# The seam between token mixing and attention, put in another order

**Profile.** How to read it: one execution, slowest core, us unless ns; L and a number is a source line. 1 busy time by engine, 2 the same in 40 slices (tenths; PEclk the granted TensorE clock), 3 DMA queues, 4 the chain that set the end, 5 groups by cost and what they waited for, 6 DMA issues and landing times.

```text
span 836.2 us, 18057 instructions
## 1 busy us (share of the span) xinstructions
PE 734.3 (88%) x6488; PEld 588.1 (70%) x6488; DVE 636.6 (76%) x2096; ACT 385.3 (46%) x763; POOL 357.5 (43%) x617
## 2 busy tenths in 40 slices
PE   2379999967689999999999999988899999999994
PEld 1268888857466677676666767755488898888894
DVE  6948898977799998999999998877256656566552
ACT  4723454343166655555556555543633333333320
POOL 3457999975065543444455443333512210222200
PEclk9789999987599999999999999998899999999998
DMA  7422222103323333222233333310000000000000
GB/s 249 138 57 57 74 66 64 39 23 109 102 83 93 93 95 86 81 80 72 65 89 94 94 87 81 88 37 2 2 1 27 26 26 26 2 26 26 26 27 25
DMA packets 49427, 53.02 MB, mean 63 GB/s; under 512 B 6050, under 2 KB 46906, under 8 KB 49338
## 3 DMA queue, kind: packets, MB, share of 16 engines
q1 hardware_dynamic: 49337, 51.87, 21.7%
HBM read 17.78 MB, written 5.24 MB: 28 GB/s over the span
## 4 chain that ended last, share of the span: by engine, by line
PE 43%; DVE 33%; POOL 12%; issue 7%; ACT 3%; DMA 1%; DVEq 0%; SPq 0%; POOLq 0%; ACTq 0%
DVE psum L1123 16%; PE psum L109 12%; PE psum L111 11%; PE psum L110 11%; DVE nmax L1123 4%; POOL y_lo L756 2%; POOL xtb L741 2%; PE psum L1222 2%; DVE ff_g_hi L1570 2%; POOL zg L745 2%; DVE parts L935 1%; DVE ct_lo L1108 1%; DVE fold_dn L371 1%; POOL x_lo L534 1%; ACT parts L916 1%
## 5 line engine op out<-in xcount | busy, mean ns | idle before, releaser
L1411 POOL TENSOR_SCALAR_AFFINE_SELECT prob<-prob 128x256 f32<-128x256 f32 x256 | 112.7, 445 | 64.9 <-ACT prob L1019 60.7
L1019 ACT ACTIVATE prob<-psum 128x448 f32<-128x448 f32 x256 | 118.5, 549 | 19.8 <-PE psum L1325 19.0
L1544 ACT ACTIVATE ff_g<-psum,b_gelu 128x512 f32<-128x512 f32 x72 | 49.7, 690 | 130.6 <-PE psum L111 129.5
L1570 DVE TENSOR_SCALAR ff_g_hi<-ff_g 128x512 fp32r<-128x512 f32 x72 | 44.6, 619 | 79.1 <-ACT ff_g L1544 79.0
L1123 DVE CUSTOM_DVE_ANT_0 psum<-psum,mask_m 128x256 f32<-128x256 f32 x256 | 102.8, 463 | 0.4 <-PE psum L1289 0.3
L109 PE MATMUL psum<-w_dn_hi,ff_g_hi 128*128 128x256 f32 x288 | 81.5, 283 | 8.6 <-DVE ff_g_lo L1572 8.6
L110 PE MATMUL psum<-w_dn_lo,ff_g_hi 128*128 128x256 f32 x288 | 80.4, 279 | 0.0
L111 PE MATMUL psum<-w_dn_hi,ff_g_lo 128*128 128x256 f32 x288 | 80.2, 279 | 0.0
L1123 DVE DVE_READ_ACCUMULATOR2_ANT nmax<- 128x1 f32 x512 | 71.8, 140 | 0.0
L866 POOL TENSOR_SCALAR xt_hi<-xt_txt_hi 128x64 fp32r<-128x64 f32 x16 | 10.1, 629 | 138.6 <-PE psum L111 138.6
L1123 DVE CUSTOM_DVE_ANT_0 psum<-psum,mask_q 128x128 f32<-128x128 f32 x256 | 67.1, 324 | 1.5
(11 more groups left out here) (225 smaller groups left out, 2168.6 us busy)
## 6 DMA issues: line engine op xcount, KB each, us to landing
q_st<-parts SPq DMA_DIRECT2D x96, 144.0 KB, 3.1
k_st<-parts SPq DMA_DIRECT2D x96, 144.0 KB, 2.6
x_raw<-in_x SPq DMA_DIRECT2D x16, 256.0 KB, 2.6
xt_raw<-in_xt SPq DMA_DIRECT2D x16, 256.0 KB, 2.7
out_h<-ff_out SPq DMA_DIRECT2D x16, 256.0 KB, 2.5
v_rep<-v_txt_dram SPq DMA_DIRECT2D x16, 128.0 KB
fold_up<-in_w_exp SPq DMA_DIRECT2D x1, 1028.0 KB, 10.3
fold_dn<-in_w_con SPq DMA_DIRECT2D x1, 1024.0 KB, 5.7
```

What stands on the lines that cost most here:

```text
L1019: act.activation(prob[:, i % HSLOTS], k.psum[:, SCORE_BANKS[i % 3], 0:W_KT1 + S], ACT.Exp).then_inc(s["exp_done"], 1)
L1411: pool.affine_select(out=v, in_=v, compare_op=ALU.is_ge, fill=0.0, base=0, pattern=[[0, 2], [1, P]], channel_multiplier=-1).then_inc(s["se ...
L1544: act.activation(g[:, c % 2], k.psum[:, UB[c % 2]], ACT.Gelu, bias=k.b_gelu[:, c:c + 1]).then_inc(s["g_ready"], 1)
L1570: dve.tensor_scalar(g_hi[:, c % 2], g[:, c % 2], 1.0, None, ALU.mult).then_inc(s["g_hi"], 1)
```

**Starting point.**

| what | before |
|---|---|
| median of three runs | 836.4 us |
| profiled execution, its own time | 837.97 us |
| its span | 836.2 us |
| TensorE busy | 734.3 us (88%) |
| VectorE busy | 636.6 us (76%) |
| ScalarE busy | 385.3 us (46%) |
| GpSimd busy | 357.5 us (43%) |
| 172 to 194 us: TensorE, VectorE, GpSimd busy; granted clock | 11.82, 17.62, 16.09 of 22 us; 0.72 |
| 194 to 208 us: the same | 12.25, 8.84, 5.08 of 14 us; 0.83 |
| 208 to 222 us: the same | 6.33, 13.83, 1.66 of 14 us; 0.66 |
| 222 to 235 us: the same | 11.11, 7.43, 2.93 of 13 us; 0.71 |
| 235 to 600 us: the same | 341.95, 316.57, 168.34 of 365 us; 0.99 |

**Task.**

```python
h = token_mix(x)                       # 16 batches, 256 tokens of 256 features: q, k, v; exp weights; division; out_w; residual; layernorm
h = concatenate([h, txt], axis=1)      # 32 text tokens behind each batch: 288 tokens
h = h + attention(layernorm(h))        # 16 heads of 16 features, causal, softmax
h = h + ffn(layernorm(h))              # butterfly weights, 1024 hidden units, gelu
```

**Modification.** In mixing's last steps VectorE makes the last division ahead of the residual of the batch before, and ScalarE normalises batch 1 earlier and rounds its turned form in mixing; GpSimd's special place for one batch's moments goes. The masks and head selectors are set at the very start, the ones beside the values at mixing's end. The text products are cut in two and stand between the first groups of maxima, with the bias product behind the third group. On GpSimd the moments of a batch come ahead of the text values. SyncE's program is not touched.

```diff
--- before.py
+++ after.py
@@ -344,6 +344,7 @@
         dve.memset(k.ones[:].bitcast(F32), 1.0)
         dve.memset(k.half_neg[:], -0.5).then_inc(k.zeroed, 1)
 
+        k.attend_masks(dve)
         dve.wait_ge(coef_in, 32)
         for n, (x, i, s) in enumerate(steps):
             if n == 1:
@@ -588,14 +589,16 @@
                 act.activation(eq[:], bank(QB), ACT.Exp, bias=k.nb_q[:], scale=-1.0).then_inc(k.eq_ready, 1)
             if turn.is_step(BATCH + 2):
                 k.attend_first["round_xt"](act)
-                for x in range(2):
-                    k.attend_first["leave_high"](act, x)
+                k.attend_second["normalise"](act)
+                k.attend_first["leave_high"](act, 0)
             if b := turn.batch(3):
                 act.wait_ge(k.y_ready, b.n + 1)
                 wait_since(act, s["out_ps"], b.n)
                 act.activation(y_hi[:], y[:], ACT.Copy).then_inc(s["y_hi_ready"], 1)
+            if turn.is_step(BATCH + 2):
+                k.attend_first["leave_high"](act, 1)
             if turn.is_step(BATCH + 3):
-                k.attend_second["normalise"](act)
+                k.attend_second["round_xt"](act)
         run_steps(step, BATCH, 5)
 
     def vector(dve):
@@ -637,12 +640,14 @@
                 dve.tensor_tensor(k.xt_txt[1][:], k.psum[:, TXTB:TXTB + 2], k.xt_txt[0][:].bitcast(F32),
                                   ALU.subtract).then_inc(k.xt_txt_lo, 1)
                 k.attend_second["stats"](dve)
-                residual(turn.batch(4))
+                k.attend_ones(dve)
                 k.attend_first["rest_xt"](dve)
                 quotient(turn.batch(3))
+                residual(turn.batch(4))
                 return
             if turn.is_step(BATCH + 3):
                 k.attend_first["split"](dve)
+                k.attend_second["rest_xt"](dve)
             if b := turn.batch(3):
                 quotient(b)
             if b := turn.batch(4):
@@ -748,13 +753,11 @@
                                    ALU.add).then_inc(k.h_ready, 1)
             if (b := turn.batch(0)) and not starts(b):
                 rest_x(pool, b)
-            if turn.is_step(BATCH + 2):
-                moments1(turn.batch(4))
             if b := turn.batch(3):
                 pool.wait_ge(s["y_hi_ready"], b.n + 1)
                 wait_since(pool, s["out_ps"], b.n)
                 pool.tensor_tensor(y_lo[:], y[:], y_hi[:].bitcast(F32), ALU.subtract).then_inc(s["y_lo_ready"], 1)
-            if (b := turn.batch(4)) and not turn.is_step(BATCH + 2):
+            if b := turn.batch(4):
                 moments1(b)
         run_steps(step, BATCH, 5)
 
@@ -814,6 +817,29 @@
 
     turned_maxima = k.psum[0:NPARTS * NH, 3, 0:S]
 
+    def set_masks(dve):
+
+        dve.wait_ge(k.tri_copied, 5)
+        dve.memset(mask_m1[:, 0:P], 0.0)
+        dve.tensor_copy(mask_m1[:, P:L], k.mask_q[:, 0:P])
+        dve.memset(mask_mt[:, 0:L], 0.0)
+        dve.tensor_copy(mask_mt[:, L:S], k.mask_txt[:]).then_inc(s["masks_set"], 1)
+        dve.memset(own_head[:], 0.0).then_inc(s["head_set"], 1)
+        dve.wait_ge(s["head_set"], 1)
+        dve.wait_ge(k.mask_steps, 4)
+        for j in range(4):
+            dve.memset(own_head[LT * j:LT * j + LT, j:j + 1], 1.0).then_inc(s["head_set"], 1)
+            dve.tensor_copy(fold_txt[LT * j:LT * j + LT], k.ident_bf[LT * j:LT * j + LT, LT * j:LT * j + LT]).then_inc(s["head_set"], 1)
+        dve.memset(ones_row[:], 1.0).then_inc(s["ones_set"], 1)
+
+    def set_ones(dve):
+
+        for i in range(2):
+            dve.memset(v_aug[i][:, :, :, HD:], 1.0).then_inc(s["ones_set"], 1)
+        dve.tensor_copy(b_v_wide, k.b_v[:].unsqueeze(2).broadcast_to([P, 2, P])).then_inc(s["b_wide"], 1)
+
+    k.attend_masks, k.attend_ones = set_masks, set_ones
+
     def stats(dve, b):
 
         dve.wait_ge(k.h_ready, b.n + 1)
@@ -1030,13 +1056,8 @@
                            ACT.Copy).then_inc(s["v_ready"], 1)
 
         def step(turn):
-            if (own_b := turn.batch(1)) and not starts(own_b):
+            if (own_b := turn.batch(1)) and own_b.n > 1:
                 round_xt(act, own_b)
-            if turn.is_step(2):
-                guard_mix(act)
-                act.wait_ge(s["v_txt_ps"], 1)
-                act.activation(v_txt.rearrange("p t d -> p (t d)"), k.psum[:, 6:8].rearrange("p b c -> p (b c)"),
-                               ACT.Copy).then_inc(s["v_txt_out"], 1)
             if own_b and not starts(own_b):
                 leave_high(act, own_b, 0)
                 leave_high(act, own_b, 1)
@@ -1050,6 +1071,11 @@
                 k.feed_first["round_xt"](act)
             if b := turn.batch(2):
                 leave_v(b)
+            if turn.is_step(2):
+                guard_mix(act)
+                act.wait_ge(s["v_txt_ps"], 1)
+                act.activation(v_txt.rearrange("p t d -> p (t d)"), k.psum[:, 6:8].rearrange("p b c -> p (b c)"),
+                               ACT.Copy).then_inc(s["v_txt_out"], 1)
             probs_b, next_b = turn.batch(3), turn.batch(0)
             for g in range(GROUPS):
                 if probs_b:
@@ -1063,23 +1089,6 @@
         run_steps(step, BATCH, 4)
 
     def vector(dve):
-        dve.memset(ones_row[:], 1.0).then_inc(s["ones_set"], 1)
-        for i in range(2):
-            dve.memset(v_aug[i][:, :, :, HD:], 1.0).then_inc(s["ones_set"], 1)
-        dve.tensor_copy(b_v_wide, k.b_v[:].unsqueeze(2).broadcast_to([P, 2, P])).then_inc(s["b_wide"], 1)
-        dve.wait_ge(k.tri_copied, 5)
-        dve.memset(mask_m1[:, 0:P], 0.0)
-        dve.tensor_copy(mask_m1[:, P:L], k.mask_q[:, 0:P])
-        dve.memset(mask_mt[:, 0:L], 0.0)
-        dve.tensor_copy(mask_mt[:, L:S], k.mask_txt[:]).then_inc(s["masks_set"], 1)
-        dve.wait_ge(s["masks_set"], 1)
-        dve.memset(own_head[:], 0.0).then_inc(s["head_set"], 1)
-        dve.wait_ge(s["head_set"], 1)
-        dve.wait_ge(k.mask_steps, 4)
-        for j in range(4):
-            dve.memset(own_head[LT * j:LT * j + LT, j:j + 1], 1.0).then_inc(s["head_set"], 1)
-            dve.tensor_copy(fold_txt[LT * j:LT * j + LT], k.ident_bf[LT * j:LT * j + LT, LT * j:LT * j + LT]).then_inc(s["head_set"], 1)
-
         def normalise_ctx(b):
 
             dve.wait_ge(s["o1_ps"], b.n + 1)
@@ -1142,6 +1151,7 @@
         def split_maxima(b):
             n = b.n
             if n == 0:
+                dve.wait_ge(s["masks_set"], 1)
                 dve.wait_ge(s["head_set"], 9)
             dve.wait_ge(s["mt_max"], n * GROUPS + GROUPS)
             wait_since(dve, s["mp_ready"], n)
@@ -1166,10 +1176,7 @@
 
         def step(turn):
             own_b, max_b, probs_b, out_b = (turn.batch(lag) for lag in (1, 2, 3, 4))
-            if turn.is_step(2):
-                dve.wait_ge(s["b_ps"], 1)
-                dve.tensor_tensor(k.rows[:, ATT_BO], k.rows[:, ATT_BO], k.psum[:, 5, 0:D], ALU.add).then_inc(s["b_out"], 1)
-            if own_b and not starts(own_b):
+            if own_b and own_b.n > 1:
                 rest_xt(dve, own_b)
             if probs_b:
                 leave_mrow(probs_b)
@@ -1195,6 +1202,9 @@
             if probs_b:
                 limit_txt(probs_b)
             for g in range(GROUPS):
+                if starts(max_b) and g == 3:
+                    dve.wait_ge(s["b_ps"], 1)
+                    dve.tensor_tensor(k.rows[:, ATT_BO], k.rows[:, ATT_BO], k.psum[:, 5, 0:D], ALU.add).then_inc(s["b_out"], 1)
                 if max_b:
                     maxima(max_b, g)
                 if own_b and not starts(own_b) and g < 2:
@@ -1231,8 +1241,6 @@
 
         def project_v(b):
             xt = (xt_hi[b.parity], xt_lo[b.parity])
-            if starts(b):
-                pe.wait_ge(s["v_txt_out"], 1)
             wait_since(pe, s["ctx_u_done"], (b.n - 1) * GROUPS)
             for t in range(2):
                 for a in range(2):
@@ -1240,14 +1248,18 @@
                                          [v[:, 2, a] for v in k.w_att], start=a == 0, stop=a == 1)
             last.then_inc(s["v_ps"], 1)
 
-        def project_all_txt():
-
-            for i in range(4):
+        def project_all_txt(tiles):
+
+            pe.wait_ge(s["v_ready"], 1)
+            for i in tiles:
                 for a in range(2):
                     last = split_product(pe, k.psum[:, 6 + i // 2, D * (i % 2):D * (i % 2) + D],
                                          [v[:, a, P * i:P * i + P] for v in k.xt_txt],
                                          [v[:, 2, a] for v in k.w_att], start=a == 0, stop=a == 1)
-            last.then_inc(s["v_txt_ps"], 1)
+            if 3 in tiles:
+                last.then_inc(s["v_txt_ps"], 1)
+
+        def project_b_v():
 
             pe.wait_ge(s["b_wide"], 1)
             for i, (a, w) in enumerate(itertools.product(range(2), k.w_att)):
@@ -1351,7 +1363,6 @@
             if turn.is_step(2):
                 pe.wait_ge(k.y_ready, BATCH)
                 pe.wait_ge(k.h1_ready, BATCH)
-                project_all_txt()
```

(8 more changed lines are left out.)

**Predicted.** A chain of hand-overs was taken to bound the seam, VectorE's maxima attention after it. Of 7.5 us gained, about 3.2 remain after the later text store: 836.4 - 3.2 = 833.2 us, range 829.0 to 836.2.

**Effect.** About level: a run takes 0.48% more time than it did.

The changed kernel took 840.63 us (median of 6 runs, 840.47 to 841.19), the kernel before 837.05 us (836.15 to 837.96) beside it: ratio 1.0048, 95% interval 1.0038 to 1.0058. It is slower by about 3.6 us; 833.2 us had been forecast. The profiled execution of the changed kernel has a span of 839.5 us, 3.3 us more than before.

A forecast was written before the change was run, and what follows sets the result against it.

The forecast's parts named there:

- The reordered seam brings the first score products to about 200 us: Seam between mixing and attention: the first score products would start at about 200 instead of 207.44.
- 0.5 and 8.1 us had been counted: Before batch 1's projection: about 0.5 us survives from the earlier last division; 8.1 us of text products goes.
- about 1 us had been counted for the low clock: Seam, TensorE: about 1 us taken off the 8.1 us for a TensorE at the low clock.
- The store leaves at about 207.9 and the stacks land at about 226: SyncE's queue: text store at about 207.9 instead of 201.78; batch 1's stacks issued by 223.3, landed at about 226.
- About 3 us then remain at batch 1's maxima: ScalarE's departure of batch 2 starts about 1.2 us earlier, its second half about 3; of 7.5 us about 3.2 remain.
- From the first maxima on, VectorE sets the pace, so whatever reaches them earlier is kept to the end: Attention from its first maxima: VectorE's maxima set the pace, so the remaining 3.2 us or so is kept.
- the sum: Seam gains of 7.5 us, less what the later text store gives back, leave about 3.2 us.
- the forecast gain: Whole kernel: 3.2 us, from 836.4 to 833.2 us; faster was given 0.74.
- The strongest way to a loss is a queue that lands the stacks 4 us later still, 838 us: SyncE's queue: stacks landing near 230 us start batch 1's maxima later than before, 838 us; slower was given 0.07.

**Why the prediction was wrong.**

The main cause of the 3.6 us: the store of the text values was moved 6.6 us later, and SyncE's queue, whose program was not touched, has batch 1's twelve stack transfers behind that store. ScalarE cannot overwrite the buffer that these transfers read until they have landed, and TensorE waits behind ScalarE. With the transfers put ahead of the store and all else as changed, the kernel took 830.09 us instead of 840.63. In the traces the change was 6.76 us ahead at batch 0's first maxima; 5.57 us of that were lost before batch 1's, and 3.85 us more in the step from batch 1's to batch 2's.

- *The reordered seam brings the first score products to about 200 us.* Right: 200.69, against 207.44 before, though two terms were off, in opposite directions. Batch 1's projection started 9.34 us earlier (192.61 instead of 201.95), where 0.5 and 8.1 us had been counted. From there to the first score products it took 8.08 us instead of 5.49, most of it at a granted clock of 0.50, where about 1 us had been counted for the low clock.
- *The store leaves at about 207.9 and the stacks land at about 226.* Nearly right: the store left at 208.40 and ScalarE was released at 227.33. The store itself was the mis-sized part; 4.34 us went by until the load behind it was issued (208.40 to 212.74), where it had been 2.93 us (the last section says what moved meanwhile). The Trainium skill, "DMA: Bandwidth & Descriptors", section "Anatomy of one DMA — SWDGE (gpsimd) path", which describes transfers issued by GpSimd, says that the DMA engines wait on no semaphore and that any such wait happens on the issuing sequencer; the trace agrees for SyncE, which issues nothing in those 4.34 us.
- *About 3 us then remain at batch 1's maxima.* Too large: 1.19 us remained. 1.3 us is the later landing. The rest is VectorE's work on q and k of batch 2, which comes ahead of those maxima: it used to subtract the first half (228.13) while ScalarE still waited for the second, and now does both halves one behind the other from 228.25 to 230.54.
- *From the first maxima on, VectorE sets the pace, so whatever reaches them earlier is kept to the end.* This is the step that failed. While the stacks were awaited TensorE had nothing to do for 5.43 us, and it came back at 0.50 of its clock for 12 us. In that step it, not VectorE, set the pace: VectorE's maxima waited 1.62 and 1.32 us for its scores, where they had hardly waited before (0.3 us in the whole execution). The step from batch 1's first maxima to batch 2's took 27.71 us instead of 23.86. The loss of 3.85 us was no term of the sum, and it alone is larger than the forecast gain. The Trainium skill, "TensorE: Matmul & The Clock Gate", section "What's actually happening", says that the array's clock has two states and that recent activity chooses between them; the trace agrees, 1.00 before the idle time and 0.50 after it. Filling the wait with 48 needless matmuls held the clock at 1.00, cut the step to 24.03 us and the time to 837.31 us.
- *The strongest way to a loss is a queue that lands the stacks 4 us later still, 838 us.* The right queue, but the landing was only 1.3 us late; the loss came from what idles behind it.
- What is left of the sum: from 1.19 us ahead at batch 1, less 3.85, attention is 2.66 us behind. Another 0.6 us came at the seam to the feed-forward, where the granted clock of the changed kernel was 0.57 from 604 to 608 us and 1.00 before in the same place of the program (601.3 to 605.3). Together 3.25, the difference of the spans being 3.3. That the second seam follows from the first is not shown. With the wait filled by the 48 needless matmuls the clock held at the first seam, and yet it was 0.60 from 600 to 604 us at the second.

The early constants cost nothing: they run on VectorE from 5.63 to 7.52 us, and the first fold starts at 8.20 instead of 8.15.

**What to carry to other kernels.**

When a producer is moved later, follow its store through the queue that issues it: every transfer behind it in program order moves too, whether it needs the data or not, and so does whatever an in-order engine does behind the value that comes back. Then price a new wait of TensorE twice, once for its length and once for the step behind it at the lower clock; here the second price was 3.85 us, some 3.7 of it the clock's, for a wait of 5.43 us. Moving both, the producer and its place in the queue, turned a loss of 3.6 us into a gain of about 7 us.

**What the runs showed of the hardware that was not expected.**

An idle stretch of 2.57 us of TensorE ahead of the transposed scores (value products done four times) was followed by a fall of the granted clock to 0.50, with a stretch of full use at 1.00 before it; one of 0.89 us was not, in four other runs and in the kernel before. The time at 0.50 is not lost in proportion: 12 us at half the clock went with a loss of 3.85 us in the step, since in the kernel before VectorE, busy 6.00 of 6 us from 236 to 242, set part of its pace.

The text store and its wait took 2.93 us in the kernel before and with the text products put back, 4.34 us in the changed kernel, and 5.02 and 4.45 us with the value products done four and five times. In the last three, and not in the first two, one transfer of the queue that the profile calls "instruction" (q8, 0.02 MB) ran while the store did. In the changed kernel the DMA share was 0.47 to 0.98 from 209.0 to 211.0 and then 0.07, 0.06 and 0.04 in the three half microseconds to 212.5, about one engine of 16; in the kernel before it fell from 1.01 to 0.47 and then to 0.00 (203.5 to 205.0). So it seems that one DMA engine served the other transfer and then did its part of the store late; no run separates the two. With the stacks put ahead, some of them still moving when the store was issued, the store and its wait took 3.27 us in the changed kernel and 3.89 us in the kernel before.
